# Norm of batch 1 and router of batch 0 placed beside the first expert's gate and up

## The edit

The last norm of the quantised phase covers batch 0 alone; the two halves of its four tiles are applied by VectorE and ScalarE. GpSimd adds all four residual tiles of batch 1. The statistics, factors and application of batch 1's norm are on VectorE in the expert phase, after batch 0's tiles are turned. The router's weights and the temperature are loaded in the quantised phase. Batch 0's tiles turn through four PSUM banks. Its scores follow the first gate and up block, its logits the second, and batch 1's tiles turn two at a time after the third and the fourth. A later batch's scores stand between the two halves of down, not ahead of both.

```diff
 # first_quant_phase, SyncE
+            sp.dma_start(g.router[:], io["w_router"].rearrange("(k p) e -> p k e", p=P)).then_inc(g.router_in, 16)
+            sp.dma_start(g.temp[:], io["temperature"].partition_broadcast(P)).then_inc(g.router_in, 16)
 # ScalarE
-            normalise(2, range(QB, U * QB))
+            normalise(2, range(QB // 2, QB))
 # VectorE
-            for u in both:
-                dve.wait_ge(qout_read[u], 2 * QB * (c + 1))
-                rows = tile(u * QB + QB // 2, QB // 2)
-                last = nc.vector.tensor_tensor(rows, rows, hidden[:, u, QB // 2:, :], ALU.add)
-            last.then_inc(res_added_dve, 1)
-            dve.wait_ge(res_added_dve, c + 1)
-            for u in both:
-                dve.wait_ge(res_added[u], c + 1)
-            norm_stats(nc, start, norm, lambda t: g.res[:, t, :], U * QB)
-            normalise(QB, U * QB)
+            dve.wait_ge(qout_read[0], 2 * QB * (c + 1))
+            rows = tile(QB // 2, QB // 2)
+            start.link(nc.vector.tensor_tensor(rows, rows, hidden[:, 0, QB // 2:, :], ALU.add))
+            dve.wait_ge(res_added[0], c + 1)
+            norm_stats(nc, start, norm, lambda t: g.res[:, t, :], QB)
+            norm_factors(nc, start, norm, QB)
+            nc.vector.scalar_tensor_tensor(shift[:], norm[1][:, :, 0], -1.0, norm[2][:], ALU.mult,
+                                           ALU.mult).then_inc(factors_ready, 1)
+            norm_apply(nc, norm, lambda t: g.res[:, t, :], range(QB // 2))
 # GpSimd
-                for t in range(QB // 2):
+                for t in range(QB if u else QB // 2):
...
 # golden_phase
+        def turn_bank(u, t):
+
+            return (side[0], side[1], ring[4], ring[5])[t] if u == 0 else side[t % 2]
...
-            sp.dma_start(wr[:], io["w_router"].rearrange("(k p) e -> p k e", p=P)).then_inc(router_in, 16)
-            sp.dma_start(temp[:], io["temperature"].partition_broadcast(P)).then_inc(router_in, 16)
 # TensorE, turn_tile
+                    if u == 1:
+                        pe.wait_ge(normed_first, 1)
...
-                if t >= 2:
+                if u and t >= 2:
                     pe.wait_ge(xturn_lo, QB * u + t - 1)
 # TensorE, batch
-                    if prepare is not None:
+                    if prepare is not None and turn:
                         turn_tile(prepare, f)
+                    if turn == 0 and f == 0:
+                        pe.wait_ge(xturn_lo, QB)
...
                     last.then_inc(gate_up_mm, 1)
+                    if turn == 0:
+                        if f == 0:
+                            pe.wait_ge(router_split, 2)
+                            score_tokens(0)
+                        elif f == 1:
+                            turn_logits(0)
+                        else:
+                            turn_tile(1, 2 * f - 4)
+                            turn_tile(1, 2 * f - 3)
...
-                if prepare is not None:
-                    score_tokens(prepare)
                 for first in (0, 2):
+                    if prepare is not None and first == 2:
+                        score_tokens(prepare)
...
             for t in range(QB):
                 turn_tile(0, t)
-            pe.wait_ge(router_split, 2)
-            score_tokens(0)
-            turn_logits(0)
 # ScalarE, silus, after the rounding of each h tile
+                    if at == 0:
+                        if f == 0:
+                            copy_logits(0)
+                        elif f >= 2:
+                            turn_tile(1, 2 * f - 4)
+                            turn_tile(1, 2 * f - 3)
+                        if f == 2:
+                            sigmoid(0)
+                            distances(0)
 # VectorE, batch, after the low part of each h tile
+                    if turn == 0:
+                        if f == 1:
+                            scale_logits(0)
+                        elif f >= 2:
+                            turn_tile(1, 2 * f - 4)
+                            turn_tile(1, 2 * f - 3)
+                        for step_of in ((), (), router_steps[:1], router_steps[1:])[f]:
+                            step_of(route)
 # VectorE, start of the phase
+            for t in range(QB):
+                turn_tile(0, t)
             dve.wait_ge(router_in, 32)
...
             chain.link(nc.vector.reciprocal(temp[:], temp[:]))
-            for t in range(QB):
-                turn_tile(0, t)
-            scale_logits(0)
+            second_rows = lambda t: g.res[:, QB + t, :]
+            norm_stats(nc, chain, norm, second_rows, QB)
+            norm_factors(nc, chain, norm, QB)
+            norm_apply(nc, norm, second_rows, range(QB)).then_inc(normed_first, 1)
```

More of the change, by code:

```diff
@@ L968, in first_quant_phase @@
         factors_ready, normed_act = m.sem("norm_factors_ready"), m.sem("normed_act")
-        res_added_dve = m.sem("res_added_dve")
         dve_step = m.sem("quant_dve_step")
@@ L1254, in golden_phase @@
         silu = m.sb("silu", [P, S])
-        wr = m.sb("router", [P, KD, E])
+        wr, temp, router_in = g.router, g.temp, g.router_in
         wr_parts = m.sb("router_parts", [P, KD, 2 * E], F32R)
-        temp = m.sb("temperature", [P, 1])
         weight = m.sb("weight", [P, NT, E])
@@ L1305, in golden_phase @@
         side = m.banks("side_bank", 2)
+        def turn_bank(u, t):
+            return (side[0], side[1], ring[4], ring[5])[t] if u == 0 else side[t % 2]
         w_in = g.expert_in
-        router_in = m.sem("router_in")
         router_split = m.sem("router_split")
@@ L1311, in golden_phase @@
         w_ready = m.sem("w_ready")
+        normed_first = m.sem("normed_first")
         xturn_mm = m.sem("xturn_mm")
@@ L1512, in turn_tile @@
                         pe.wait_ge(qout_read, 2 * QB * (B - PAIR))
+                    if u == 1:
+                        pe.wait_ge(normed_first, 1)
                     if u > 0:
                         pe.wait_ge(logit_scaled, u)
-                if t >= 2:
+                if u and t >= 2:
                     pe.wait_ge(xturn_lo, QB * u + t - 1)
                 for k in range(KD):
-                    last = nc.tensor.transpose(side[t % 2][:, k * P:(k + 1) * P],
+                    last = nc.tensor.transpose(turn_bank(u, t)[:, k * P:(k + 1) * P],
                                                g.res[:, u * QB + t, k * P:(k + 1) * P], g.ident[:])
@@ L1744, in turn_tile @@
                 at = u % PAIR * S + t * P
-                nc.scalar.activation(x_hi[:, :, at:at + P], side[t % 2][:].rearrange("p (k n) -> p k n", k=KD),
+                nc.scalar.activation(x_hi[:, :, at:at + P], turn_bank(u, t)[:].rearrange("p (k n) -> p k n", k=KD),
                                      ACT.Copy).then_inc(xturn_hi, 1)
@@ L1770, in silus @@
                             late_step(u, s)
-                    if prepare is not None:
+                    if prepare is not None and n >= KF:
                         turn_tile(prepare, f)
-                    if route is not None and f == 0:
+                    if route is not None and f == 0 and n:
                         sigmoid(route)
@@ L1846, in _ @@
                 turn_tile(0, t)
-            split(0, range(2, 6))
-            copy_logits(0)
-            split(0, range(6, SPLITS))
+            split(0, range(2, SPLITS))
             for w in range(E):
@@ L1960, in turn_tile @@
                 at = u % PAIR * S + t * P
-                nc.vector.tensor_tensor(x_lo[:, :, at:at + P], side[t % 2][:].rearrange("p (k n) -> p k n", k=KD),
+                nc.vector.tensor_tensor(x_lo[:, :, at:at + P], turn_bank(u, t)[:].rearrange("p (k n) -> p k n", k=KD),
                                         x_hi[:, :, at:at + P].bitcast(F32), ALU.subtract).then_inc(xturn_lo, 1)
@@ L2037, in batch @@
                         sum_tokens(f)
-                    if route is not None and f == 0:
+                    if route is not None and f == 0 and turn:
                         router_steps[0](route)
@@ L2045, in batch @@
                     dve.wait_ge(h_split, n + 1)
-                    if route is not None and f + 1 < len(router_steps):
+                    if turn == 0:
[6 more added lines that the diff above has]
+                            step_of(route)
+                    elif route is not None and f + 1 < len(router_steps):
                         router_steps[f + 1](route)
@@ L2296, in build @@
         g.expert_in = [m.sem(f"{k}_in") for k in ("gate", "up", "down")]
+        g.router = m.sb("router", [P, KD, E])
+        g.temp = m.sb("temperature", [P, 1])
+        g.router_in = m.sem("router_in")
         first_quant_phase(nc, g, io)
```

## What the kernel has to compute

```python
x = _layernorm(x + attention(x))
x = _layernorm(x + quantised_mlp(x))           # int8-like linears, one set of weights per batch
x = _layernorm(x + golden_ffn(x))

def golden_ffn(x):                              # B, T, D = 4, 512, 512; 8 experts, F = 512
    inh = sigmoid(x @ Wr / temperature)         # router scores, [B, T, 8]
    weights = golden_weights(inh)               # zone, fallback by rank, rows scaled to sum 1
    h = silu(x @ Wg[e]) * (x @ Wu[e])           # for every expert e
    return sum(weights[..., e] * (h @ Wd[e]))
```

## The kernel as it stood

| what | value |
|---|---|
| median of 3 runs | 2143.81 us (2143.75 to 2147.21) |
| the profiled execution's own time | 2149.71 us |
| its span | 2147.8 us |
| its mean granted TensorE clock | 0.967 |
| TensorE matmul busy | 1999.5 us (93%) |
| VectorE busy | 1332.1 us (62%) |
| ScalarE busy | 799.7 us (37%) |
| GpSimd busy | 669.7 us (31%) |

### Its profile

One profiled execution on the slowest core, in us unless ns is written; L12 is line 12 of the kernel. 1 busy time (PEld: TensorE's weight loads), 2 busy tenths in 40 slices (PEclk: granted clock), 3 DMA queues, 4 the chain that ended last, 5 costly groups with the idle time before them and its releaser, 6 DMA issues.

```text
span 2147.8 us, 27439 instructions
## 1 busy us (share of the span) xinstructions
PE 1999.5 (93%) x9745; PEld 1646.1 (77%) x9752; DVE 1332.1 (62%) x2816; ACT 799.7 (37%) x1740; POOL 669.7 (31%) x548
## 2 busy tenths in 40 slices
PE   7699999999999999935599999999999899999997
PEld 6578888888888888834478787788877688888886
DVE  5567777777777777788654344634355655554556
ACT  4344444444444444425323232222323333333331
POOL 1211112222111111102303332233203476677772
PEclk9899999999999999977699999999999999999999
DMA  4100000000000000030202210131112011111101
GB/s 174 46 26 14 13 14 12 13 12 13 12 13 12 13 12 1 1 117 1 89 0 72 86 59 21 59 79 59 27 63 79 0 40 59 60 59 60 59 20 40
DMA packets 63960, 86.58 MB, mean 40 GB/s; under 512 B 16129, under 2 KB 28289, under 8 KB 63873
## 3 DMA queue, kind: packets, MB, share of 16 engines
q1 hardware_dynamic: 50560, 82.27, 11.2%
q10 hardware_dynamic: 13312, 3.15, 0.9%
HBM read 78.07 MB, written 4.19 MB: 38 GB/s over the span
## 4 chain that ended last, share of the span: by engine, by line
PE 42%; DVE 6%; POOL 1%; ACT 1%; issue 1%; ACTq 0%; DMA 0%; SPq 0%; POOLq 0%; DVEq 0%
PE ring_bank L91 12%; PE ring_bank L93 12%; PE ring_bank L92 12%; PE side_bank L93 2%; PE side_bank L92 2%; PE side_bank L91 2%; DVE ring_bank L2041 1%; DVE late_amax L1865 1%; PE side_bank L1527 1%; DVE h_lo L2043 0%; ACT h_hi L1781 0%; DVE res L2061 0%; DVE sum_x L2082 0%; PE side_bank L1477 0%; DVE norm_out_stats L2065 0%
## 5 line engine op out<-in xcount | busy, mean ns | idle before, releaser
L867 POOL TENSOR_TENSOR qrot_swapped<-qrot_swapped,sin 128x512 f32<-128x512 f32 x32 | 41.5, 1297 | 588.8 <-DVE qrot_swapped L757 588.8
L2061 DVE SCALAR_TENSOR_TENSOR res<-ring_bank,weight,res 128x512 f32<-128x512 f32 x128 | 92.1, 748 | 202.7 <-PE ring_bank L93 202.6
L91 PE MATMUL ring_bank<-hi_down,h_hi 128*128 128x512 f32 x512 | 201.4, 393 | 6.5 <-DVE h_lo L2043 6.5
L93 PE MATMUL ring_bank<-hi_down,h_lo 128*128 128x512 f32 x512 | 200.4, 391 | 0.0
L686 ACT ACTIVATE probs<-score_bank,neg_max 128x512 f32<-128x512 f32 (+3 forms) x256 | 132.7, 526 | 175.7 <-DVE neg_max L774 175.7
L2184 POOL TENSOR_TENSOR lo_gate<-raw_gate,hi_gate 128x512 fp32r<-128x512 f32 x36 | 46.9, 1303 | 403.3 <-ACT hi_gate L1694 401.2
L91 PE MATMUL ring_bank<-xt_hi,hi_gate 128*128 128x512 f32 x372 | 150.9, 406 | 0.0
L2041 DVE TENSOR_TENSOR ring_bank<-ring_bank,silu 128x512 f32<-128x512 f32 x72 | 50.1, 696 | 156.8 <-ACT silu L1779 156.7
L92 PE MATMUL ring_bank<-xt_lo,hi_gate 128*128 128x512 f32 x372 | 146.9, 395 | 0.0
L93 PE MATMUL ring_bank<-xt_hi,lo_gate 128*128 128x512 f32 x372 | 146.6, 394 | 0.0
L1779 ACT ACTIVATE silu<-ring_bank 128x512 f32<-128x512 f32 x72 | 43.1, 598 | 251.7 <-PE ring_bank L93 228.6
(11 more groups left out here) (428 smaller groups left out, 5753.1 us busy)
## 6 DMA issues: line engine op xcount, KB each, us to landing
raw_gate<-in_w_g SPq DMA_DIRECT2D x16, 1024.0 KB, 5.3
raw_up<-in_w_u SPq DMA_DIRECT2D x16, 1024.0 KB, 7.5
raw_down<-in_w_d SPq DMA_DIRECT2D x16, 1024.0 KB, 5.2
res<-in_x SPq DMA_DIRECT2D x4, 1024.0 KB, 8.2
raw_o<-in_w_o_t SPq DMA_DIRECT2D x8, 512.0 KB, 3.8
out_y<-res SPq DMA_DIRECT2D x8, 512.0 KB, 3.3
x_t<-in_x_t SPq DMA_DIRECT2D x3, 1024.0 KB, 5.8
raw_q<-in_wq_nope SPq DMA_DIRECT2D x8, 384.0 KB, 3.2
```

What stands on the lines that cost most here:

```text
L91: nc.tensor.matmul(out, w_hi, x_hi, start=start, stop=False)
L93: return nc.tensor.matmul(out, w_lo, x_hi, start=False, stop=stop)
L867: nc.gpsimd.tensor_tensor(rot_swapped[:], rot_swapped[:], g.sin[:], ALU.mult).then_inc(rope_swapped, 1)
L2061: nc.vector.scalar_tensor_tensor(row, down[t][:], weight[:, u * QB + t, e:e + 1], row, ALU.mult, ALU.add).then_inc(down_added, 1)
```

## Measured

Change in run time: -0.64%.

The changed kernel takes 2131.39 us (median of 4, 2129.15 to 2133.19); the kernel before takes 2144.37 us (median of 4, 2143.75 to 2147.21). The ratio is 0.9936 with a 95% interval of 0.9921 to 0.9951: 13.0 us faster.

A forecast was written before the change was run, and what follows sets the result against it. TensorE was taken to bound the expert phase once its first products run. The end of the quantised phase (5.4 us) and start of the expert phase (10.3) sum to 15.7 us off 2143.8, or 2128 us, range 2123 to 2134.

The forecast's parts named there:

- the first batch: Start of the expert phase: it ended 59 us in before and should take 48 to 49 us, giving 10 to 11 us.
- the idle time: First batch of the expert phase: 1 to 2 us of idle time counted in its 48 to 49 us.
- the slow first products: First batch of the expert phase: 2 us more for the slow first products, at 0.43 us instead of 0.23.
- the scores: First batch of the expert phase: two scores counted at 4 to 6 us.
- The end of the quantised phase, about 5.4 us less: Last norm: residual add 2.89 to about 1.45 us, statistics 2.4 less, aggregation 0.3 less, ScalarE's applications 1.4 less.
- The first gate product about 5 us into the phase: Start of the expert phase: four turned tiles, without the temperature wait and with a bank each; 15.7 us in before.
- Down products ahead of the tile that TensorE awaited: End of the first batch: the tile awaited at 1084.4, behind a 3.67 us reduction, now has down products ahead of it.
- Batch 1's norm, "some 8 us of VectorE", hidden beside the first 24 products: Start of the expert phase: the second batch's norm lies beside the first 24 products and should be hidden.
- The way to a slower time: Expert phase: VectorE slowed beside GpSimd's splits, TensorE waits, 144 products 0.20 us slower; about 2157 us; chance of slower 0.02.
- The rest of the phase keeps the gain: Rest of the expert phase: bound by TensorE with its order unchanged, so the gain should reach the end.

## Review

### Why the prediction was right or wrong

The forecast was 2128 us in a range of 2123 to 2134, 15.7 us less than before. Measured were 2131.39 us, 13.0 us less (ratio 0.9936, 0.9921 to 0.9951). The range held; the gain was forecast 2.7 us too large. Nearly all of that is in the first batch, the stretch from the first transpose of the expert phase to batch 1's first product: the forecast had 48 to 49 us (its terms add up to 47.4 to 50.4), and it took 51.2. One term, the idle time, was 4 to 5 us too small: 1 to 2 us were forecast, and there were 3.4 us of waits and 2.8 us of slow products behind one of them. Two others, the slow first products and the scores, were together some 3 us too large, and about a microsecond is spread over small gaps. So the forecast lies as near as it does partly by luck.

**The main cause of the outcome.** The gain is made at one place, the gap in TensorE's work between two phases. The end of the quantised phase is 5.2 us shorter, and the first batch of the expert phase takes 51.2 us and not 58.9, 7.7 us less. Within the batch, the first gate product starts 10.2 us sooner (5.06 us into the phase, before 15.24) and the stretch behind the last gate and up block is 3.2 us shorter, while a new wait and the slow products behind it give 5.8 us back. Experiments bound the parts. Loading the router's weights early brought the first gate product of the kernel before 3.5 us forward; putting batch 0's scores in front again in the changed kernel put it 6.1 us back. That leaves 0.6 us of the 10.2 for all else, the four banks among it. With batch 1's scores ahead of down again the kernel took 2138.9 us, 7.5 us more than changed. With only the router's loads moved, the kernel before took 2140.3 us, 4 to 7 us less. Against that, each of the two moves that the change is named for is worth little on top of the other: with the norm back in the quantised phase it took 2134.7 us (3.3 us more), with batch 0's scores in front again 2133.5 us, the same ratio of 0.9936 as the full change. Both taken back at once was not tried.

**The end of the quantised phase, about 5.4 us less.** Right: 9.18 us and not 14.35, 5.2 less, by fewer tiles in the add, the statistics and the applications. The add fell by 1.1 us (2.89 to 1.76), where 1.4 were forecast.

**The first gate product about 5 us into the phase.** Right: 5.06 us. The forecast also had 2 us for slow first products; they ran at full clock in the profiled execution. In three other kernels with the same program up to that point none, six and six were slow, and with the norm back in the quantised phase ten were, so the term varies from one execution to the next. That none were slow here is luck.

**The scores of two batches in 4 to 6 us.** Too high: 1.87 and 1.85 us, since both ran within a stretch of granted clock 1.00.

**Down products ahead of the tile that TensorE awaited.** Right: the scores are no longer waited for, where TensorE stood 3.4 us, and the only wait left in that stretch is 0.4 us for a tile of h. With the scores put back ahead of down it waits 5.8 us.

**Batch 1's norm, "some 8 us of VectorE", hidden beside the first 24 products; 1 to 2 us of idle time.** This step failed. The norm took 12.9 us. The forecast named the slowing of VectorE beside GpSimd's splits as its rival, but the sum priced it at nothing. VectorE's steps on 128x4 elements took 1.08 and 1.14 us where they take 0.17 alone, since each ended only with the GpSimd piece (1.30 us) that ran beside it; with GpSimd made to wait until the norm was done it took 7.2 us. Of the 5.7 us between the two, 1.6 were in the four applications and the rest in the small steps. So VectorE came 8 us late to the first tile of h, and ScalarE late to the copy of the logits behind it. TensorE stood for 3.0 us and then ran 14 products at 0.43 us and not 0.23, 2.8 us more. Without the norm the kernel took 2128.9 us; with the norm and GpSimd waiting, 2127.1 us. That is a microsecond from the forecast, but its first batch took 45.2 us and not the 48 to 49 of the sum, so the agreement is again partly luck. The page "SBUF — State Buffer" of the Trainium skill, section "Who interferes with whom", says that VectorE and GpSimd share one pair of ports as an exclusive lock, which a VectorE instruction with two inputs in SBUF or in a two-port mode needs, and that the one that comes second is blocked for the other's whole instruction. By that rule the trace agrees: the slow steps end at 1042.45, 1043.83 and 1045.20 us, GpSimd's pieces at 1042.43, 1043.81 and 1045.18, and the statistics, with one input, kept their 1.86 us. Some of the slow steps have one input too, and whether these ran in a two-port mode the trace does not show. That GpSimd's work slows the norm is shown by the run in which GpSimd waits; that the ports are the reason rests on the page's rule and on these matching ends.

**The way to a slower time.** The forecast's rival was this very mechanism, with TensorE waiting at each turn and 144 products at the low clock, 29 us. The mechanism came, once and milder: 14 products and one wait, 5.8 us. The splits of the later experts lie behind products already running, and nothing of the kind shows there.

**The rest of the phase keeps the gain.** Right: batch 1's first product came 15.8 us sooner in the trace and the first store 15.9 us. The whole profiled span is 16.9 us shorter, but 3.0 us of that were there before the shortened work begins.

What stays open: why early loads of the router give 4.3 us in the batch when the wait taken away was 1.8. The clock's timing and less overlap with GpSimd account for it in the trace, but neither was isolated. What four banks for the first turns give alone was not tried.

### What to carry to other kernels

Work moved beside busy engines is to be priced at what it costs there: look at which other engine runs in that stretch, not only at whether the receiving engine is idle. A chain of tiny dependent VectorE steps beside GpSimd's elementwise pieces was the worst case here, as a step can wait for a whole piece; letting GpSimd wait, where its results are not yet needed, was worth 4.3 us for one added wait. And a short wait of TensorE can cost about twice its length when the clock falls behind it (3.0 us of wait and 2.8 us of slow products here), so take out small waits in a stretch that is otherwise full before shortening what lies ahead of it.

### What the runs showed of the hardware

- A VectorE step of 0.16 to 0.19 us took 1.05 to 1.17 us beside GpSimd's pieces of 1.30 us and 0.59 us beside those of about 0.8; four applications of 128x512 took 3.48 us and not 1.92. The batch-norm statistics did not slow down.
- After a wait of 3.0 us TensorE's granted clock was 0.53 for the next 6.8 us. With the later scores ahead of down, a wait of 1.6 us in the same place was followed by eight products 0.43 us apart (from 1054.5 us on). A wait of 0.4 us in the changed kernel had no such effect.
- The same instructions meet another clock from one execution to the next. In kernels equal up to the first gate product, its first 0 to 6 products ran at 1.2 GHz. In the quantised phase, where nothing is changed yet, 16 transposes took 1.97 us in the kernel before and 3.52 in the kernel after (granted clock 1.00 and 0.68 in that stretch), and the 32 products behind them 8.54 and 7.08 us (0.80 and 1.00). From the start of these transposes to the end of the products it was 14.25 us before and 12.55 after, 1.7 us less. Four runs of the changed kernel had spans from 2127.2 to 2131.2 us, so single spans are not to be compared closer than some 4 us.
